# Dividing the softmax probabilities on GpSimd, between the two steps of the rotary embedding

**Profiler page.** One profiled execution on the slowest core, in us unless ns is written; L12 is line 12 of the kernel. 1 busy time (PEld: TensorE's weight loads), 2 busy tenths in 40 slices (PEclk: granted clock), 3 DMA queues, 4 the chain that ended last, 5 costly groups with the idle time before them and its releaser, 6 DMA issues.

```text
span 1398.1 us, 26491 instructions
## 1 busy us (share of the span) xinstructions
PE 1322.5 (95%) x8206; PEld 1167.0 (83%) x8207; DVE 1014.7 (73%) x3022; ACT 1003.3 (72%) x2697; POOL 891.5 (64%) x743
## 2 busy tenths in 40 slices
PE   4777899899999999999999999999999999999997
PEld 2466799878998889889888988898889888988996
DVE  7789777667677667766776677677767676777676
ACT  4744688688777777777777777777777777777775
POOL 1555766546765775577657765775676658666763
PEclk9988999999999999999999999999999999999999
DMA  9633477842001000200010001000100010001000
GB/s 324 223 98 95 149 225 221 175 133 68 24 1 60 29 20 5 73 14 19 16 61 16 16 16 61 20 13 16 61 20 12 16 61 24 9 16 54 23 1 31
DMA packets 55727, 88.08 MB, mean 63 GB/s; under 512 B 5680, under 2 KB 40624, under 8 KB 55600
## 3 DMA queue, kind: packets, MB, share of 16 engines
q1 hardware_dynamic: 45232, 61.30, 13.5%
q0 software_dynamic: 6912, 18.88, 5.4%
q10 hardware_dynamic: 3456, 6.29, 1.3%
HBM read 59.19 MB, written 27.26 MB: 62 GB/s over the span
## 4 chain that ended last, share of the span: by engine, by line
PE 73%; DVE 11%; ACT 5%; issue 4%; POOL 3%; DMA 2%; POOLq 0%; ACTq 0%; DVEq 0%; SPq 0%
PE bank L1103 49%; PE bank L1366 6%; PE bank L1343 5%; PE bank L1290 5%; PE bank L1367 4%; PE bank L1289 4%; POOL xs L475 2%; DVE ohp L923 2%; DMA xs<-xn_rows,slot_cur 1%; DVE oht L924 1%; ACT p L716 1%; DVE p L1020 1%; DVE xT L841 1%; DVE stats L779 1%; ACT rot L706 1%
## 5 line engine op out<-in xcount | busy, mean ns | idle before, releaser
L500 POOL TENSOR_TENSOR rot<-rot,keep 128x512 f32<-128x512 f32 x256 | 336.3, 1314 | 305.7 <-ACT rot L707 305.5
L505 POOL TENSOR_TENSOR qk<-qcos,rot 128x512 f32<-128x512 f32 x256 | 328.8, 1285 | 62.6 <-DVE qcos L1003 28.6
L1103 PE MATMUL bank<-x_cur,wqkv_hi 128*128 128x512 f32 x896 | 300.3, 416 | 0.0
L1020 DVE TENSOR_SCALAR p<-p,rsum 128x128 f32<-128x128 f32 (+1 forms) x512 | 274.7, 576 | 9.0
L1011 DVE CUSTOM_DVE_ANT_0 p<-bank,keep 128x128 f32<-128x128 f32 (+1 forms) x512 | 145.4, 321 | 159.9 <-PE bank L1290 159.5
L1103 PE MATMUL bank<-wo_hi,ao 128*128 128x256 f32 x1024 | 245.2, 302 | 3.2 <-DVE g L1043 2.3
L716 ACT ACTIVATE p<-p,nmax 128x128 f32<-128x128 f32 (+1 forms) x512 | 216.1, 426 | 22.4 <-DVE nmax L1011 22.3
L706 ACT COPY rot<-bank 64x512 f32<-64x512 f32 x256 | 149.1, 582 | 93.5 <-PE bank L1103 90.6
L1103 PEld LDWEIGHTS bank<-wo_hi,ao 128*128 128x128 f32 x1024 | 175.4, 189 | 5.4 <-DVE g L1043 4.2
L749 ACT CAST ao<-bank 128x256 fp32r<-128x256 f32 x256 | 95.0, 371 | 117.1 <-PE bank L1367 112.7
L1003 DVE TENSOR_TENSOR qcos<-bank,keep 128x512 f32<-128x512 f32 x256 | 175.5, 685 | 4.8 <-ACT rot L707 4.2
(11 more groups left out here) (178 smaller groups left out, 2915.1 us busy)
## 6 DMA issues: line engine op xcount, KB each, us to landing
slot_rows<-yc SPq DMA_DIRECT2D x80, 128.0 KB
ffn_stage<-in_we ACTq DMA_DIRECT2D x24, 256.0 KB, 3.8
qkv_stage<-in_wqkv SPq DMA_DIRECT2D x18, 256.0 KB
xg<-in_x SPq DMA_DIRECT2D x8, 512.0 KB, 8.4
xn_rows<-xn SPq DMA_DIRECT2D x8, 512.0 KB, 5.7
xT_groups<-xT_raw SPq DMA_DIRECT2D x8, 512.0 KB, 4.2
shared_rows<-ysh SPq DMA_DIRECT2D x8, 512.0 KB, 4.3
x_next_raw<-xT_groups SPq DMA_DIRECT2D x8, 512.0 KB, 5.8
```

Of the source, the lines that this page charges most:

```text
L500: nc.gpsimd.tensor_tensor(rot, rot, sin, ALU.mult).then_inc(s["d_sin"], 1)
L505: nc.gpsimd.tensor_tensor(m["qk"][head_par][par][:, :], m["qcos"][par][:, :], m["rot"][par][:, :], ALU.add).then_inc(s["d_rope"], 1)
L1020: last = ts(m["p"][par][:, cols], m["p"][par][:, cols], m["rsum"][par][:, k:k + 1], None, ALU.mult)
L1103: last = mm(dst, w[a], v[b], start=start and i == 0, stop=stop and i == 2, skip_group_check=shared_bank)
```

**Timings so far.**

| | before |
|---|---|
| median of 3 runs | 1399.49 us (1397.94 to 1404.28) |
| profiled execution | 1399.92 us, span 1398.1 us |
| TensorE (PE) busy | 1322.5 us, 95% |
| VectorE (DVE) busy | 1014.7 us, 73% |
| ScalarE (ACT) busy | 1003.3 us, 72% |
| GpSimd (POOL) busy | 891.5 us, 64% |

**Reference program.**

```python
q_r = q * cos + _rotate_half(q) * sin          # the same for k
scores = jnp.einsum('bhnd,bhkd->bhnk', q, k) * scale
scores = jnp.where(valid[None, None], scores, -jnp.inf)   # j > i - 64 and j <= i
att = jax.nn.softmax(scores, axis=-1)
out = jnp.einsum('bhnk,bhkd->bhnd', att, v)
y = jnp.einsum('bni,di->bnd', out, w_o)
```

**Change tried.** The two scaling instructions leave VectorE's program, which keeps the reciprocal and its signal `d_rc`. GpSimd waits for that signal and scales the probabilities, after its sine product of unit u + 3 and ahead of its sum. `d_pn` still releases the transposes.

```diff
                 nc.gpsimd.tensor_tensor(rot, rot, sin, ALU.mult).then_inc(s["d_sin"], 1)
+
+            def normalise(g, par):
+                pool.wait_ge(s["d_rc"], g + 1)
+                for k, cols in enumerate((slice(0, 128), slice(192, 384))):
+                    last = nc.gpsimd.tensor_scalar(m["p"][par][:, cols], m["p"][par][:, cols], m["rsum"][par][:, k:k + 1], None, ALU.mult)
+                last.then_inc(s["d_pn"], 1)
+
+            def rope_sum(r, par, head_par):
                 pool.wait_ge(s["d_cos"], r + 1)
                 pool.wait_ge(s["d_sin"], r + 1)
-
-            def rope_sum(par, head_par):
                 nc.gpsimd.tensor_tensor(m["qk"][head_par][par][:, :], m["qcos"][par][:, :], m["rot"][par][:, :], ALU.add).then_inc(s["d_rope"], 1)
...
             def group(it, more):
                 for u in range(U):
                     if more or u + 3 < U:
                         rope(it * U + u + 3, (u + 3) % 2)
-                        rope_sum((u + 3) % 2, ((u + 3) // 2) % 2)
+                    if more or u + 1 < U:
+                        normalise(it * U + u + 1, (u + 1) % 2)
+                    if more or u + 3 < U:
+                        rope_sum(it * U + u + 3, (u + 3) % 2, ((u + 3) // 2) % 2)
...
             def normalise(g, par):
                 dve.wait_ge(s["d_exp"], g + 1)
                 nc.vector.reciprocal(m["rsum"][par][:, :], m["psum_"][par][:, :]).then_inc(s["d_rc"], 1)
-                dve.wait_ge(s["d_rc"], g + 1)
-                for k, cols in enumerate((slice(0, 128), slice(192, 384))):
-                    last = ts(m["p"][par][:, cols], m["p"][par][:, cols], m["rsum"][par][:, k:k + 1], None, ALU.mult)
-                last.then_inc(s["d_pn"], 1)
```

More of the change, by code:

```diff
@@ L508, in _ @@
                 rope(r, r % 2)
-                rope_sum(r % 2, r // 2)
+                rope_sum(r, r % 2, r // 2)
+            normalise(0, 0)
             wait_slot_rows(pool)
```

**Effect.** The kernel now needs 16.0% more time.

The changed kernel takes 1621.97 us (1621.09 to 1623.63, 4 runs) against 1399.69 us: a ratio of 1.1596, with a 95% interval from 1.1566 to 1.1625. That is 222 us slower, and just above the predicted range.

What follows compares the result with a forecast made beforehand. TensorE was taken to set the time, its in-order scores stalling behind GpSimd's delayed sum: 1399.5 + 140 (127 stalls of 1.1 us) + 10 for gathers gives about 1550 us, range 1495 to 1620.

Steps and rivals of the forecast that it cites:

- nothing is won on VectorE: VectorE's 1.06 us scaling ends at 810.87, before the transposes after the 811.02 scores; removing it takes nothing off the path.
- the sum gets onto the path: GpSimd's sum, ending 0.47 us ahead of the scores, must now wait for reciprocal and scaling, ending at about 812.1.
- only every second unit stalls: On TensorE, only every second unit's scores wait for a fresh sum: about 127 stalls of 1.1 us, 140 us.
- The cost of the scaling: GpSimd's two scalings, 128 and 192 columns, expected to take 0.9 us, at most about 1.0 us.
- The start of the stall: TensorE's scores, due at 811.02, were to start some 1.1 us later, once GpSimd's sum ends.
- the prediction's own sum: On GpSimd from 809.78: 0.15 for handovers, 0.9 scaling, 1.28 rotary sum, ending about 812.1 against scores at 811.02.
- The gathers: GpSimd's 1.04 us gather issues, after the sum in 64 units, push back the next sine product: 10 us allowed.
- The rival for a time that is not slower: GpSimd's sum has a unit more room, only TensorE's transposes wait; about 1399 us; chance within 0.5%: 0.04.

**Why the prediction had the right direction and too small a size.**

The main cause of the slowdown: on GpSimd the scaling stands between the reciprocal and the rotary sum, and TensorE's scores of every second unit wait for that sum. Reciprocal, scaling, sum and scores became one chain, longer than a unit. The gap between scores rose from 4.22 to 5.58 us in every second unit, and 127 such stalls of 1.36 us make 173 of the 222 us. The time lies 72 us above the 1550 us predicted: some 33 us of them are the cost of the scaling, some 22 us the gathers, and some 17 us a rest.

- **That nothing is won on VectorE: right.** In the kernel before TensorE set the time, with scores 4.22 us apart, and VectorE's scaling ended before the transposes needed it. VectorE lost 246 us of work, and the kernel got no faster for it.
- **That the sum gets onto the path: right.** With the scaling left on VectorE, and GpSimd's sum made only to wait for the reciprocal, the kernel already took 1437.72 us, with long gaps of 4.39 us. With the scaling on GpSimd behind the sum it took 1496.3 us, against 1621.97 us in front of it.
- **That only every second unit stalls: right.** 127 waits of the scores for the sum, and gaps that alternate between 5.57 and 4.23 us.
- **The cost of the scaling: mis-sized, and the largest part of the miss.** The prediction took 0.9 us for the two instructions, and at most about 1.0 us, by a slope between an 8-column copy (186 ns) and a 512-column sum of two tensors (1285 ns). As a pair they take 1.34 us (means: 605 ns for 128 columns and 774 ns for 192). From there the stall became 1.36 us and not 1.1: 127 x 0.26 = 33 us. The step that failed was to hold that a copy's fixed cost also holds for this instruction, and that one input is cheaper by the column than two: even on 8 columns it took 306 ns, and from 128 to 192 columns it cost 2.64 ns a column (169 ns for 64), where the sum of two tensors takes at most 2.51 (1285 ns for 512). The Trainium skill, in GPSIMD Engine Reference, section Engine selection, calls one-input element work on this engine roughly line-rate. For this multiplication by a value of each partition the trace does not agree, and the trace decides.
- **The start of the stall: a smaller error the other way, and luck.** With 1.34 us in it the prediction's own sum gives a stall of 1.53 us, more than was measured. It counted from 811.02, where TensorE begins to load the scores' weights beside earlier matmuls; in the kernel before the first matmul of these scores starts 0.23 us later:

```profile
811.25 0.38 PE L1289 MATMUL bank<-qk 128*128 128x128 f32 x2
```

  In a stalled unit the weight load and the first matmul both start as the sum ends (907.31). From 811.25 the same sum gives 1.30 us, near the 1.36 measured; so part of the missing cost was hidden.
- **The gathers: mis-sized.** The prediction allowed 10 us for GpSimd's 64 gather issues. With plain loads from another queue in their place the kernel took 1590.45 us, so beside the long scaling they cost some 30 us. With the scaling cut to 8 columns the long gaps around the issues went down as well, since sine product, scaling, sum and issue then take some 4.2 us.
- **The rest.** 173 + 32 leaves some 17 us, which no run isolated. Part of it is TensorE's clock. In eight short units of the changed kernel, each behind a long gap of 6.28 to 7.83 us, the scores followed after 5.49 to 5.80 us in place of 4.22, at a mean granted clock of 0.70 to 0.76; this is at most some 12 us, as the gap behind such a unit can be shorter (5.58 us in place of 6.27). One of them:

```profile
1018.70 0.54 PE L1295 MATMUL bank<-qk 128*128 128x128 f32 x2 [2.64 <-POOL qk L511]
1019.03 0.85 PE L1296 MATMUL bank<-qk 128*128 128x192 f32 x2
```

  TensorE had stood still for 2.64 us. From 1019.05 to 1022.40 its granted clock was 0.50, the level of 1.2 GHz, and the pair of score matmuls that takes 0.49 us elsewhere took 0.85. In the kernel before no stretch between two scores shows less than 1.00, and other gaps as long were followed by no drop. The first and last units and VectorE's other work stay candidates for what is left.

The rival for a time that is not slower, that the sum has a unit more of room, fell: the scores follow the sum by 0.05 us. The other reading of the profile, that GpSimd is simply full (76% busy, 64% of the chain that ended last), falls for most units with the sum put first: the same work took 126 us less. It stands for the eight units of each group around the gather issues, which take 42.86 us with the scaling before the sum, 43.14 us with it behind, and 33.77 us in the kernel before. For the other units it falls again with the scaling cut to 8 columns, where GpSimd rested 0.74 us ahead of the scaling and the kernel still took 1477.69 us.

**What to carry to other kernels.**

Before an instruction goes into an idle stretch of an in-order engine, ask what its input waits for, and who waits for what the engine does next: idle time ahead of a result that is due soon is no free room. Here a wait alone cost 3%, and the same work behind that result instead of in front of it was 126 us cheaper. An instruction's cost on another engine is not to be drawn from rows of other forms without a wide range, and the unit in which that engine is busiest has to be summed as well as the usual one.

**What was not expected of the hardware.**

GpSimd's sum is held up by VectorE. In the changed kernel, while VectorE subtracted two tensors of 1024 columns, a sum took 2.11 us in place of some 1.28 us (timeline):

```profile
1011.22 1.22 DVE L1069 TENSOR_TENSOR x_next<-x_next_raw,x_next 128x1024 fp32r<-128x1024 f32 x1
...
1011.47 2.11 POOL L511 TENSOR_TENSOR qk<-qcos,rot 128x512 f32<-128x512 f32 x1
```

VectorE's instruction ended at 1012.44, and 1.14 us later the sum was done. This lay on the path: a gather issue and the next sine product came behind the long sum, and the next scores followed only 7.15 us after those of 1011.88. It works the other way too. With the sum waiting for the reciprocal and the scaling on VectorE, the two scalings took 1.57 us beside a sum of 1.31 us, and in the kernel before they took 1.06 us, ending 0.32 us after the sum that had begun first. The instruction that comes later is the slow one: with the wait alone the first scaling, ahead of the sum, takes 289 ns on the mean and the second 1320 ns; in the kernel before, where the sum begins first, they take 844 and 308 ns. The Trainium skill, in SBUF — State Buffer, section Who interferes with whom, says that the two engines share a pair of ports as an exclusive lock, and that of two instructions that both need it the later blocks until the earlier is done; these rows agree. The move frees VectorE of such waits, but VectorE was not on the path.
